# The second half of the row maxima, moved from the second to the fourth position of a hand-ordered attention step

## The chip, the cores and the metric

The kernel runs on one core of a Trainium2 chip. The metric is the device time of one execution in microseconds (us): lower is better. TensorE (PE) does matmuls and transposes, VectorE (DVE) and ScalarE (ACT) read its results from PSUM, GpSimd (POOL) helps on SBUF, and SyncE (SP) issues the DMAs. The engines run on their own and meet through semaphores.

## The reference

Sixteen sequences of 112 tokens of width 256 pass a cross-attention block and then a mixture-of-experts attention block, both with a residual. The change touches only the first of them:

```python
x = x + _L0_xcond_ref(_layernorm(x), ctx_1024, ctx_1024, condB_tau, fside_BxS2_0, ...)
x = x + _L0_ffn_ref(_layernorm(x), ...)

def _L0_xcond_ref(query, key, value, tau, delta, Wq, bq, Wk, bk, Wv, bv, Wo, bo):
    B, S, D, H = (2, 512, 256, 16)
    DK = D // H
...
    scores = jnp.einsum('bhqd,bhkd->bhqk', q, k)
    scores = scores * tau[:, :, None, None] + delta[:, None, None, :]
    scores = scores / jnp.sqrt(jnp.asarray(DK, scores.dtype))
    p_attn = jax.nn.softmax(scores, axis=-1)
    x = jnp.einsum('bhqk,bhkd->bhqd', p_attn, v)
...
    return x @ Wo.T + bo
```

Here there are 16 heads of 16, 112 queries and 375 keys for each of the 16 batch elements.

## The kernel before

Three blocks follow one another: the cross attention (`cross_block`, about the first 416 us), the expert attention (`attend_block`) and the output experts (`output_block`). The change is in the first.

`cross_block` walks over the batch in steps b = -2 to 17. A step has 12 positions `u`, and at each of them every engine has its own list of what it issues there, for several batch elements at once: step b projects k, q and v of element b + 2, computes the scores and row maxima of b + 1, the transposed scores, exponentials and half of the weighted values of b, the other half and the output projection of b - 1, and splits the second layer norm of b - 2. The order on each engine is written out by hand in its `step(b)`; semaphores do the rest.

The softmax needs a maximum per row (query) and head before the exponential. `scores(b + 1, g)` on PE computes plain scores for two heads; `maximum` (L524) on DVE reduces them, and copies four groups at a time into `a_nmd` (L529). There are two halves n = 0 and 1 of four groups each. `max_transpose(b, n)` (L669) turns a half on PE, ACT's `max_high` (L375) makes its rounded high part `a_mr`, DVE's `max_low` (L464) makes `a_mx`, high and low parts interleaved, and SP's `maxima(b, n)` (L210) stacks these as extra rows onto the q operand `a_qst` with two DMAs of 3.5 KB. `scores_t(b, u)` (L680) then computes transposed scores from `a_kst` and `a_qst` with the maximum already subtracted; its u = 0 waits for the first half (`m_in0`), u = 6 for the second (`m_in1`). `softmax` (L400) takes the exponential on ACT two tiles behind.

PSUM bank 4 is shared: the transposes of the layer-normed x (`x_transpose`), of the attention output (`attention_transpose`) and of x2 (`x2_transpose`), all issued by L597, the q projection (L626), and the transposed maxima in a corner of the same bank. The waits in these functions keep them apart in time: a transposed maximum is read by ACT and DVE before the next user of the bank writes.

SP issues all DMAs of this block from one queue, in the order of its own `step(b)`: loads for later steps, `store_x2`, `maxima(b, 1)`, `stack_k` for two halves of k (four DMAs each, L186 and L188), `stack_q` (six DMAs, L204), `store_x1` (L220) and `maxima(b + 1, 0)`. A wait of one of them holds all behind it.

Further names: `k_low` (L457) finishes the low part of k and so frees `stack_k`; `q_scaled` (L474) reads the q projection from bank 4; `attended` (L495, L497) normalises the weighted values into `a_af`, which `attention_transpose` takes; `x2_low` (L519) splits x2; `weighted` is L696, `v_project` and `k_project` are L591, `output_project` is L724.

Of the kernel before, what the change touches and what calls it, by code (L numbers as in the profile page):

```python
# [88 lines left out]
def cross_block(nc, t, dr):  # L89
# [5 lines left out]
    with ExitStack() as ctx:  # L95
# [61 lines left out]
        def _(sp):  # L157
# [67 lines left out]
            def step(b):  # L225
                if has(b + 1):
                    load_values(b + 1)
                if has(b + 3):
                    load_ctx(b + 3)
                    load_x(b + 3)  # L230
                if has(b - 2):
                    store_x2(b - 2)
                if has(b):
                    maxima(b, 1)
                if has(b + 2):
                    stack_k(b + 2, 0)
                if has(b + 2):
                    stack_k(b + 2, 1)
                    stack_q(b + 2)
                if b == B - 2:  # L240
                    sp.wait_ge(s["st_sc"], UN * b)
                    for i in range(N_QKW):
                        sp.dma_start(*qk_piece(t, dr, i)).then_inc(t["qkw_in"][i], 16)
                if has(b - 1):
                    store_x1(b - 1)
                if has(b + 1):
                    maxima(b + 1, 0)
                if has(b):
                    load_residual(b)
# [93 lines left out]
        @block.scalar  # L343
        def _(act):
            a = nc.scalar

            def c_high(b):
                act.wait_ge(s["ctx_in"], 16 * b + 16)
                if b:
                    act.wait_ge(s["vp"], 2 * b)  # L350
                a.copy(ch[:], cst[:]).then_inc(s["c_hi"], 1)

            def x_copy(b):
                act.wait_ge(s["xT"], b + 1)
                if b:
                    act.wait_ge(s["qp"], b)
                a.copy(xt[:], tbank).then_inc(s["xt"], 1)

            def k_high(b, m):
                if b:  # L360
                    act.wait_ge(s[f"k_in{m}"], 64 * b)
                act.wait_ge(s["kp"], KD * b + m + 1)
                a.activation(kh[:, m], PS[:, 6, 0:SKP], ACT.Identity, bias=bk[:, m:m + 1]).then_inc(s["k_hi"], 1)

            def q_high(b):
                act.wait_ge(s["qf"], 2 * b + 2)
                if b:
                    act.wait_ge(s["q_in"], 96 * b)
                a.copy(qh[:], qf[:]).then_inc(s["q_hi"], 1)

            def max_high(b, n):
                act.wait_ge(s["mT"], 2 * b + n + 1)
                if 2 * b + n:
                    act.wait_ge(s["m_lo"], 2 * b + n)
                a.copy(mr[:], PS[0:4 * QUAD, 4, KD * S + n * S:KD * S + n * S + S]).then_inc(s["m_hi"], 1)  # L375

            def weighted_copy(b):
                act.wait_ge(s["pv"], 2 * b + 2)
                if b:
                    act.wait_ge(s["oT"], b)  # L380
                a.copy(od[:], PS[:, 5, 0:4 * S]).then_inc(s["od"], 1)

            def attention_copy(b):
                act.wait_ge(s["aT"], b + 1)
                if b:
                    act.wait_ge(s["op"], b)
                a.copy(at[:], tbank).then_inc(s["at"], 1)

            def x2_high(b):
                act.wait_ge(s["x2T"], b + 1)  # L390
                if b:
                    act.wait_ge(s["x2_out"], 16 * b)
                a.copy(x2s[:, 0], tbank).then_inc(s["x2_hi"], 1)

            def softmax(b, u):
                act.wait_ge(s["st_sc"], UN * b + u + 1)
                n = UN * b + u
                if n >= RING:
                    act.wait_ge(s["pv"], (n - RING) // (UN // 2) + 1)
                a.activation(pf[n % RING][:], PS[0:KC, 2 + n % 2, 0:4 * S], ACT.Exp).then_inc(s["p"], 1)  # L400

            def step(b):
                for u in range(UN):
                    if u == 0 and has(b - 2):
                        x2_high(b - 2)
                    if has(b):
                        softmax(b, u)
                    if u == 1 and has(b):
                        max_high(b, 1)
                    if u == 1 and has(b + 2):  # L410
                        k_high(b + 2, 0)
                        x_copy(b + 2)
                    if u == 2 and has(b - 1):
                        weighted_copy(b - 1)
                    if u == 4 and has(b + 2):
                        q_high(b + 2)
                    if u == 4 and has(b + 2):
                        k_high(b + 2, 1)
                    if u == 6 and has(b - 1):
                        attention_copy(b - 1)  # L420
                    if u == 9 and has(b + 1):
                        max_high(b + 1, 0)
                    if u == 9 and has(b + 3):
                        c_high(b + 3)

            c_high(0)
            act.wait_ge(s["d_q"], 1)
            a.copy(d_hi, d_q).then_inc(s["d_hi"], 1)
            for n in split:
                act.wait_ge(s[n + "_in"], 16)  # L430
                a.copy(flat(w_hi[n]), flat(w_full[n])).then_inc(s["w_hi"], 1)
            act.wait_ge(s["d_out"], 48)
            for b in range(-2, B + 2):
                step(b)

        @block.vector
        def _(dve):
# [93 lines left out]
            def step(b):  # L531
                for u in range(UN):
                    if u == 0 and has(b - 2):
                        x2_low(b - 2)
                    if u in S_AT and has(b + 1):
                        maximum(b + 1, S_AT.index(u))
                    if u == 1 and has(b):
                        max_low(b, 1)
                    if u == 1 and has(b + 2):
                        k_low(b + 2, 0)  # L540
                    if u == 3 and has(b + 2):
                        q_scaled(b + 2)
                    if u == 4 and has(b - 1):
                        attended(b - 1)
                    if u == 4 and has(b + 2):
                        k_low(b + 2, 1)
                    if u == 5 and has(b + 3):
                        stats(b + 3)
                    if u == 7 and has(b + 2):
                        values(b + 2, 0)  # L550
                    if u == 7 and has(b - 1):
                        residual_sum(b - 1)
                    if u == 9 and has(b + 2):
                        values(b + 2, 1)
                    if u == 9 and has(b + 1):
                        max_low(b + 1, 0)
                    if u == 10 and has(b - 1):
                        x2_norm(b - 1)
                    if u == 10 and has(b + 3):
                        norm(b + 3)  # L560
# [22 lines left out]
        def _(pe):  # L583
# [15 lines left out]

            def x_transpose(b):  # L600
                pe.wait_ge(s["xn"], b + 1)
                if has(b - 2):
                    pe.wait_ge(s["m_lo"], 2 * (b - 2) + 2)
                elif b:
                    pe.wait_ge(s["qf"], 2 * b)
                transposed(xn).then_inc(s["xT"], 1)
# [49 lines left out]

            def max_transpose(b, n):
                pe.wait_ge(s["mxd"], 2 * b + n + 1)
                if n:
                    pe.wait_ge(s["m_lo"], 2 * b + 1)  # L660
                    if has(b - 2):
                        pe.wait_ge(s["x2_lo"], b - 1)
                elif has(b - 2):
                    pe.wait_ge(s["at"], b - 1)
                elif b:
# [41 lines left out]

            def attention_transpose(b):
                pe.wait_ge(s["af"], b + 1)
                if has(b + 3):  # L710
                    pe.wait_ge(s["qf"], 2 * (b + 3) + 2)
                elif has(b + 1):
                    pe.wait_ge(s["m_lo"], 2 * (b + 1) + 2)
                else:
                    pe.wait_ge(s["x2_lo"], b)
                transposed(af).then_inc(s["aT"], 1)
# [17 lines left out]
            def step(b):  # L734
                for u in range(UN):
# [3 lines left out]
                        k_project(b + 2, 0)  # L739
                    if u in S_AT and has(b + 1):  # L740
                        scores(b + 1, S_AT.index(u))
                    if u == 1 and has(b):
                        max_transpose(b, 1)
                    if u == 1 and has(b + 2):
                        x_transpose(b + 2)
                    if u == 1 and has(b - 1):
# [4 lines left out]
                        k_project(b + 2, 1)  # L751
                    if u == 3 and has(b - 1):
                        weighted_transpose(b - 1)
                    if u == 5 and has(b - 1):
                        attention_transpose(b - 1)
                    if u == 6 and has(b + 2):
# [702 lines left out]
```

## Time and profile before

| what | before |
|---|---|
| median of 3 runs | 1341.18 us (1336.81 to 1343.9) |
| profiled execution: time, span | 1341.18 us, 1339.2 us |
| busy share of the span: PE, DVE, ACT, POOL | 87%, 70%, 35%, 15% |
| mean granted TensorE clock | 0.950 |

The span runs from the first to the last instruction. In the rows below a line stands for a line of the kernel; a timeline row has start, duration, engine, line, operation, tile written and tile read, and in brackets how long the engine was idle before it and what ended that. SPq is SP's DMA issue. Neighbouring instructions of one line are merged (x2, x4), and the duration is then that of all.

### The profile page before, as it was taken

To read this page: it belongs to the slowest core of one execution; us is meant where nothing else is said; L and a number is where in the kernel's file an instruction comes from. 1 tells how busy PE (TensorE), PEld (TensorE's weight loads), DVE (VectorE), ACT (ScalarE), POOL (GpSimd) and SP (SyncE) were. 2 spreads that over 40 slices of the span, in tenths; PEclk is the share of its full clock that TensorE was granted. 3 is DMA by queue.
4 is the path that set the end of the run, shared out by engine and by line. 5 is a ranking of instruction groups with operands and counts; after the bars stand their busy time and mean duration, and the time that the engine had idled before them with its cause. 6 is when DMAs were issued, how large, how long until landed. Compare 5 with 4: busy or idle time off the path is not lost. (4 is left out here: it accounts for less than half of the span.)

```text
span 1339.2 us, 24150 instructions
## 1 busy us (share of the span) xinstructions
PE 1169.4 (87%) x7888; PEld 975.9 (73%) x7888; DVE 941.0 (70%) x2148; ACT 475.1 (35%) x1139; POOL 196.0 (15%) x178
## 2 busy tenths in 40 slices
PE   3678878787875899999999999999838999999998
PEld 3566767676755678787878787888727888888887
DVE  4666767677744766666666666666559898898897
ACT  1234444444443223232323232323234344344343
POOL 4222323232321300000000000000045000000000
PEclk9888989899987899999999999999959999999999
DMA  6676767666634010101010101010267666666653
GB/s 124 111 108 136 121 130 120 135 119 139 109 111 144 2 38 22 42 19 43 15 43 15 43 15 43 15 43 16 93 230 265 220 198 207 224 204 220 213 195 103
DMA packets 148161, 147.12 MB, mean 110 GB/s; under 512 B 48364, under 2 KB 143232, under 8 KB 147072
## 3 DMA queue, kind: packets, MB, share of 16 engines
q1 hardware_dynamic: 148096, 146.27, 42.1%
q8 instruction: 38, 0.62, 0.2%
q14 instruction: 27, 0.22, 0.1%
HBM read 106.37 MB, written 15.65 MB: 91 GB/s over the span
## 5 line engine op out<-in xcount | busy, mean ns | idle before, releaser
L1357 PE MATMUL ps<-c_ow,c_wh 128*128 (+1 forms) x896 | 326.4, 407 | 36.5 <-DVE c_wl L1306 36.5
L1054 DVE SCALAR_TENSOR_TENSOR b_vacc<-ps,b_gate,b_vacc 112x128 f32<-112x128 f32 x896 | 246.5, 344 | 130.3 <-ACT b_vacc L955 82.7
L1358 PE MATMUL ps<-c_ow,c_wl 128*128 (+1 forms) x896 | 255.9, 286 | 0.0
L1357 PEld LDWEIGHTS ps<-c_ow,c_wh 128*128 128x128 f32 x896 | 173.5, 194 | 81.8 <-issue 38.2
L1135 PE MATMUL ps<-v_hi,b_x2v 128*112 128x512 f32 x640 | 211.3, 399 | 0.0
L1288 ACT CAST c_wh<-ps 128x512 fp32r<-128x512 f32 x224 | 131.1, 588 | 201.0 <-DVE ps L1312 162.5
L524 DVE TENSOR_REDUCE a_nm<-ps 112x2 f32<-112x750 f32 x128 | 119.9, 937 | 103.7 <-PE ps L653 101.7
L1312 DVE TENSOR_TENSOR ps<-c_cx,c_gb 128x512 f32<-128x512 f32 x224 | 170.3, 783 | 19.9 <-DMA c_gb<-gscr 19.8
L1358 PEld LDWEIGHTS ps<-c_ow,c_wl 128*128 128x128 f32 x896 | 174.7, 195 | 0.0
L1306 DVE TENSOR_TENSOR c_wl<-ps,c_wh 128x512 fp32r<-128x512 f32 x224 | 153.7, 688 | 27.0 <-ACT c_wh L1288 18.8
L400 ACT ACTIVATE a_pf<-ps 125x448 f32<-125x448 f32 x192 | 102.3, 542 | 169.8 <-PE ps L680 169.3
L1135 PEld LDWEIGHTS ps<-v_hi,b_x2v 128*112 128x112 f32 x640 | 112.5, 176 | 35.3
L1135 PE MATMUL ps<-v_lo,b_x2v 128*112 128x512 f32 x320 | 127.2, 398 | 0.0
L1135 PE MATMUL ps<-b_late_hi,b_x2v 128*112 128x512 f32 x384 | 124.9, 392 | 0.0
L955 ACT ACTIVATE b_vacc<-ps,b_gate 112x128 f32<-112x128 f32 x128 | 48.1, 377 | 191.1 <-PE ps L1135 191.1
L653 PE MATMUL ps<-a_kst,a_qst 114*112 114x376 f32 x256 | 73.7, 371 | 33.6 <-DVE a_nm L524 33.3
L680 PE MATMUL ps<-a_qst,a_kst 128*125 128x224 f32 x384 | 86.0, 316 | 14.7 <-DMA a_qst<-a_mx 14.2
L900 POOL TENSOR_TENSOR b_att<-b_att,b_rden 112x896 f32<-112x896 f32 x16 | 27.0, 1685 | 466.2 <-DVE b_rden L1036 466.2
L1115 PE MATMUL ps<-b_x2a,b_qk_hi 128*128 128x224 f32 x512 | 88.1, 277 | 0.0
L680 PEld LDWEIGHTS ps<-a_qst,a_kst 128*125 128x125 f32 x384 | 64.8, 202 | 26.4 <-issue 19.5
L1135 PEld LDWEIGHTS ps<-b_late_hi,b_x2v 128*112 128x112 f32 x384 | 67.0, 174 | 22.0
L1115 PEld LDWEIGHTS ps<-b_x2a,b_qk_hi 128*128 128x128 f32 x512 | 79.4, 196 | 0.0
(154 smaller groups left out, 1708.8 us busy)
## 6 DMA issues: line engine op xcount, KB each, us to landing
c_gb<-gscr SPq DMA_DIRECT2D x56, 1024.0 KB, 5.1
a_kst<-a_kh SPq DMA_DIRECT2D x64, 188.0 KB
cscr<-b_cs SPq DMA_DIRECT2D x32, 224.0 KB, 2.5
c_stage<-in_ow SPq DMA_DIRECT2D x7, 1024.0 KB, 9.0
c_cx<-cscr SPq DMA_DIRECT2D x7, 1024.0 KB, 5.9
a_cst<-in_ctxT SPq DMA_DIRECT2D x16, 376.0 KB, 4.1
a_kst<-a_kl SPq DMA_DIRECT2D x32, 188.0 KB
v_lo_full<-in_vw SPq DMA_DIRECT2D x16, 320.0 KB, 3.6
```

The lines of the kernel that those rows point to most:

```text
L400: a.activation(pf[n % RING][:], PS[0:KC, 2 + n % 2, 0:4 * S], ACT.Exp).then_inc(s["p"], 1)
L524: v.tensor_reduce(nm[:, n, :, g % QUAD], PS[0:S, 0:2, 0:SK], AX.X, ALU.max, negate=True).then_inc(s["mx"], 1)
L653: m = mm(PS[0:S, half, 0:SKP], qst[b % 3][0:ROWS_S, g, S * half:S * half + S], kst[b % 3][0:ROWS_S, g], start=True, stop=True)
L680: m = mm(PS[0:KC, 2 + n % 2, j * 2 * S:(j + 1) * 2 * S], kst[b % 3][:, i, KC * c:KC * c + KC], qst[b % 3][:, i], start=True, stop=True)
L1054: ins = v.scalar_tensor_tensor(out=vacc[:, h], in0=PS[0:S, u % 4, k * P:(k + 1) * P], scalar=gate[:, G * odd + h, e:e + 1], in1=vacc[:, h] ...
L1115: m = mm(PS[:, 5 - i % 2, 2 * j * S:2 * (j + 1) * S], l[:, k, c], x2a[:, r, k], start=(n == 0), stop=(n == 5))
L1135: m = mm(PS[0:S, u % 4], x2v[:, l, k], expert_columns(r, k, h, half * 512), start=(n == 0), stop=(n == 5))
L1288: a.copy(wh[q][:], w[q]).then_inc(s["w_hi"], 1)
L1306: v.tensor_tensor(wl[q][:], w[q], wh[q][:].bitcast(F32), ALU.subtract).then_inc(s["w_lo"], 1)
L1312: v.tensor_tensor(w[q], spread(cx[slot][:, h], 1, 2), gb[odd][:, 2 * q:2 * q + 2], ALU.mult).then_inc(s["w"], 1)
L1357: mm(PS[:, 4 + 2 * slot + i], wh[q][:, e, r], ow[:, he], start=(first and e == 0), stop=False, skip_group_check=True)
L1358: m = mm(PS[:, 4 + 2 * slot + i, 0:D], wl[q][:, e, r], ow[:, he, 0], start=False, stop=False, skip_group_check=True)
```

## The change

`max_transpose(b, 1)` on PE moves from u = 1 to the end of u = 3; `max_high(b, 1)` on ACT from u = 1 to u = 4, behind `q_high`; `max_low(b, 1)` on DVE from u = 1 to u = 4, between `attended(b - 1)` and `k_low(b + 2, 1)`. SP issues `maxima(b, 1)` behind `stack_k(b + 2, 0)` instead of ahead of it. The waits that guard bank 4 follow the new order: `x_transpose(b + 2)` waits for the first maxima of b and for `x2_low(b - 2)`, no longer for the second maxima; `max_transpose(b, 1)` waits for `q_scaled(b + 2)`; and `attention_transpose(b - 1)` for the second maxima. No operation is added or dropped.

```diff
--- before.py
+++ after.py
@@ SP step
                 if has(b - 2):
                     store_x2(b - 2)
+                if has(b + 2):
+                    stack_k(b + 2, 0)
                 if has(b):
                     maxima(b, 1)
-                if has(b + 2):
-                    stack_k(b + 2, 0)
@@ ACT step
                         softmax(b, u)
-                    if u == 1 and has(b):
-                        max_high(b, 1)
...
                     if u == 4 and has(b + 2):
                         q_high(b + 2)
+                    if u == 4 and has(b):
+                        max_high(b, 1)
@@ DVE step
-                    if u == 1 and has(b):
-                        max_low(b, 1)
...
                     if u == 4 and has(b - 1):
                         attended(b - 1)
+                    if u == 4 and has(b):
+                        max_low(b, 1)
@@ x_transpose(b)
                 pe.wait_ge(s["xn"], b + 1)
+                if has(b - 4):
+                    pe.wait_ge(s["x2_lo"], b - 3)
                 if has(b - 2):
-                    pe.wait_ge(s["m_lo"], 2 * (b - 2) + 2)
+                    pe.wait_ge(s["m_lo"], 2 * (b - 2) + 1)
@@ max_transpose(b, n)
-                if n:
-                    pe.wait_ge(s["m_lo"], 2 * b + 1)
-                    if has(b - 2):
-                        pe.wait_ge(s["x2_lo"], b - 1)
+                if n and has(b + 2):
+                    pe.wait_ge(s["qf"], 2 * (b + 2) + 2)
+                elif n:
+                    pe.wait_ge(s["x2_lo"], b - 1)
@@ attention_transpose(b)
                 pe.wait_ge(s["af"], b + 1)
-                if has(b + 3):
-                    pe.wait_ge(s["qf"], 2 * (b + 3) + 2)
-                elif has(b + 1):
+                if has(b + 1):
                     pe.wait_ge(s["m_lo"], 2 * (b + 1) + 2)
@@ PE step
-                    if u == 1 and has(b):
-                        max_transpose(b, 1)
...
                     if u == 3 and has(b - 1):
                         weighted_transpose(b - 1)
+                    if u == 3 and has(b):
+                        max_transpose(b, 1)
```

## Rows read from the trace of the kernel before

**Rows 1.** The cores: span and mean granted clock.
```profile
core 0: 1339.2 us, clock 0.950
```
**Rows 2.** Waits of PE's matmuls, eleven steps: total us, times, longest.
```profile
PE ps L653 <- DVE a_nm L524: 22.4, 33, 0.8
PE ps L597 <- DVE a_mx L464: 13.2, 11, 1.3
...
PE ps L680 <- DMA a_qst<-a_mx: 3.8, 6, 0.9
```
**Rows 3.** Timeline of step b = 10, end of u = 0 and u = 1.
```profile
286.68 0.39 DVE L519 TENSOR_TENSOR a_x2s<-ps,a_x2s 128x224 fp32r<-128x224 f32 x1
...
287.71 0.50 PE L653 MATMUL ps<-a_kst,a_qst 114*112 114x376 f32 x2
...
288.05 0.26 PE L669 MATMUL ps<-ident,a_nmd 112*16 112x112 f32 x1
...
289.10 0.31 DVE L464 SCALAR_TENSOR_TENSOR a_mx<-a_mr,a_keep_hi,ps 16x112 fp32r<-16x112 f32 x1
...
289.56 0.38 PE L597 MATMUL ps<-ident,a_xn 112*128 112x112 f32 x2 [1.25 <-DVE a_mx L464]
```
**Rows 4.** Timeline of the same step, u = 4 to 6.
```profile
295.50 0.58 ACT L363 ACTIVATE a_kh<-ps,a_bk 128x376 fp32r<-128x376 f32 x1
...
296.28 0.42 DVE L497 TENSOR_TENSOR a_af<-ps,a_rs 112x256 f32<-112x256 f32 x1
...
296.62 0.60 DVE L457 SCALAR_TENSOR_TENSOR a_kl<-ps,a_bk,a_kh 128x376 fp32r<-128x376 f32 x1
...
296.76 0.41 PE L597 MATMUL ps<-ident,a_af 112*128 112x112 f32 x2
...
296.94 0.46 PE L680 MATMUL ps<-a_qst,a_kst 128*125 128x224 f32 x2
```
**Rows 5.** Timeline of the same step, SP's queue and DVE from u = 6 on.
```profile
297.25 0.55 SPq L186 DMA_DIRECT2D a_kst<-a_kh  x1
...
300.41 0.94 DVE L524 TENSOR_REDUCE a_nm<-ps 112x2 f32<-112x750 f32 x1 [0.16 <-PE ps L653]
...
304.24 0.31 DVE L464 SCALAR_TENSOR_TENSOR a_mx<-a_mr,a_keep_hi,ps 16x112 fp32r<-16x112 f32 x1
...
304.70 1.34 SPq L210 DMA_DIRECT2D a_qst<-a_mx  x2
```
**Rows 6.** Timeline: two hand-offs of the first maxima, b = 9 and b = 15.
```profile
259.61 0.31 DVE L464 SCALAR_TENSOR_TENSOR a_mx<-a_mr,a_keep_hi,ps 16x112 fp32r<-16x112 f32 x1
...
260.88 1.35 SPq L210 DMA_DIRECT2D a_qst<-a_mx  x2
...
263.46 0.45 PE L680 MATMUL ps<-a_qst,a_kst 128*125 128x224 f32 x2 [0.76 <-DMA a_qst<-a_mx]
...
389.50 0.32 DVE L464 SCALAR_TENSOR_TENSOR a_mx<-a_mr,a_keep_hi,ps 16x112 fp32r<-16x112 f32 x1
...
389.84 1.28 SPq L210 DMA_DIRECT2D a_qst<-a_mx  x2
...
392.35 0.67 PE L680 MATMUL ps<-a_qst,a_kst 128*125 128x224 f32 x4 [0.46 <-DMA a_qst<-a_mx]
```
**Rows 7.** Two stretches (PE, PEld, DVE, ACT, POOL busy, clock, DMA); `x_transpose`, b = 11, 12.
```profile
104.00:105.00 1.00, 1.00 (x6) 0.99 (x5) 0.00 (x0) 0.12 (x1) 0.00 (x0) 0.50 0.68 225
...
329.00:330.00 1.00, 1.00 (x5) 1.00 (x4) 0.61 (x3) 0.44 (x1) 0.00 (x0) 0.50 0.66 130
...
310.65 0.38 PE L597 MATMUL ps<-ident,a_xn 112*128 112x112 f32 x2 [1.25 <-DVE a_mx L464]
...
333.03 0.38 PE L597 MATMUL ps<-ident,a_xn 112*128 112x112 f32 x2 [1.16 <-DVE a_mx L464]
```
**Rows 8.** Timeline of step b = 15, u = 4 to 6.
```profile
398.69 0.42 DVE L497 TENSOR_TENSOR a_af<-ps,a_rs 112x256 f32<-112x256 f32 x1
...
399.35 0.46 PE L680 MATMUL ps<-a_qst,a_kst 128*125 128x224 f32 x2
```

## The prediction

> **What bounds the kernel now.** The page and the cores [rows 1] give one core, a span of 1339.2 us inside a profiled execution of 1341.18 us, which is also the median of the three runs, so the sum below is made against 1341.2 and needs no correction. No engine is full over the span, so I did not reason from busy shares but from the waits of the stage that the change touches, the cross-attention stage, which fills about the first 416 us with one step per batch element. There TensorE (PE) executes one written-out order and every step looks like its neighbours. The view of PE's waits over eleven steps [rows 2] shows what PE stands still for: VectorE's row maxima (2.0 us a step), the bounce of the second maxima through ScalarE and VectorE at `u` = 1 (13.2 us in 11 waits, 1.2 us each), and the landing of the first maxima at `u` = 0 (3.8 us in 6 waits). PE is in order, so a wait at its head delays everything behind it. That makes PE's order the clock of the stage, and I costed the change by walking through one step of it. The step taken is b = 10, between the `x_transpose` rows at 289.56 and 310.65 us: 21.09 us, with no other disturbance [rows 3, 7].
>
> **What is removed at u = 1.** Today PE ends the first scores, issues `max_transpose(b, 1)` at 288.05, and cannot issue `x_transpose(b + 2)` before 289.56, because that waits for `max_low(b, 1)`, which ends at 289.41 [rows 3]. After the change `x_transpose` waits for the split of `x2` of two steps back, over at 286.68 + 0.39 = 287.07 [rows 3], and for the first maxima, done a step earlier. So it starts where `max_transpose` starts today, at 288.05: everything behind it moves up by 1.51 us. The transpose itself returns at `u` = 3, where it waits for the scaled q; PE's next matmul starts a few hundredths after such a small one, for which I charge 0.05. Net, PE reaches `u` = 4 about 1.46 us earlier. If x2's split were late the gain would be smaller by just that; the cover is 288.05 - 287.07 = 0.98 us.
>
> **What is added at u = 4 to 6.** The second maxima now start a round trip late: ScalarE's copy comes behind `q_high`, VectorE's `max_low` comes behind `attended(b - 1)`, then SP issues two DMAs, and `scores_t(b, 6)` on PE needs them landed. Today's clock for this place: `q_high` has made way for the next ScalarE instruction at 295.50, the normalised output `a_af` ends at 296.28 + 0.42 = 296.70, the next VectorE instruction starts at 296.62, `attention_transpose` at 296.76 and `scores_t(b, 6)` at 296.94 [rows 4]. Shifted up by 1.46, `max_low` starts at 295.16 and, at 0.31 us [rows 3], ends at 295.47; ScalarE's copy was ready before. The bound from the other side would be that `max_low` finds its input late; ScalarE's place at 295.50 - 1.46 = 294.04 leaves a full us, so I use 295.47. `attention_transpose` now also waits for it: 295.5 instead of 295.3, of no account, because what follows waits longer.
>
> The price of the DMA hand-off is in the trace, at the first maxima, the same two issues by the same line: `max_low` ends at 389.50 + 0.32, SP issues at 389.84, PE starts at 392.35, having waited 0.46; and in the other example issue at 260.88, PE at 263.46, having waited [rows 6]. So 0.02 to 0.03 us to the issue and 2.51 to 2.58 us from there to the matmul: 2.6 us. `scores_t(b, 6)` therefore starts at 295.47 + 2.6 = 298.07 against 296.94 today: each step is 1.13 us longer, the 1.46 gained less a stall of 2.6. Fourteen steps (b = 0 to 13) have both sides: +15.8 us. Behind the stalled `scores_t(b, 6)` on PE are the value projections, the output projection and all later scores, so VectorE runs dry and cannot work ahead.
>
> **The last two steps** (b = 14, 15) have no `x_transpose`, so nothing is gained at `u` = 1. In b = 15 `a_af` ends at 398.69 + 0.42 = 399.11, `max_low` then ends about 399.5, landed 402.1, against `scores_t` at 399.35 [rows 8]: +2.8 us. For b = 14 I take the same: together +5.5.
>
> **What SP's order gives back.** SP now issues the early k rows before the second maxima, which costs nothing: they go out as soon as their half of k is split. But it issues the maxima ahead of the late k rows and the six q rows. Today that chain runs from 297.25 to 304.70 [rows 5], 7.45 us, and the first maxima of the next element wait behind it: in the example the queue is late by 260.88 - 259.92 = 0.96 us [rows 6]. In the new order the chain starts at 295.5 with 1.34 us of maxima in front, and is through at about 295.5 + 1.4 + 7.45 = 304.35, while the next `max_low(b + 1, 0)` is due at 304.55 + 1.13 = 305.7 [rows 5]. So SP has slack where it had none, and the 3.8 us of PE's waits for that landing [rows 2] should go. The Trainium skill (Perfetto Trace Analysis, What "DMA-bound" means) counts the issuing engine's sequencer as a resource of its own that can bound a stage, as SP's back-to-back rows here do today; by that reading a queue with one more transfer ahead of its burst loses rather than wins, which is a rival below. The sum so far: 15.8 + 5.5 - 3.8 = +17.5.
>
> **The clock.** PE's granted clock falls to 0.50, the 1.2 GHz level, in seven stretches between 103 and 332 us, of which the first and the last stand in [rows 7], each at the end of a step, just after PE has been thinly used while it waits for maxima. Such a stretch costs about 22.38 - 21.09 = 1.29 us, by the step from 310.65 to 333.03 that holds the last of them [rows 7] and waits nowhere else. The change takes one gap away beside them (u = 1) and makes a longer thin patch at u = 4 to 6, with 2.1 us of full stop. From below: all seven vanish, -9.0. From above: one in each of 14 steps, +18.1. The patch is nearest to the one at the step's end, where 7 of 12 steps fall, which would be 14 x 7/12 x 1.29 = +10.5; the removed gap works the other way, so I take half, +5.
>
> **Sum:** 1341.2 + 17.5 + 5 = 1363.7, say 1364 us.
>
> **The rivals.**
> *The wait is hidden (the other side).* If the maxima had landed before PE wants them, all of the gain at `u` = 1 would stay: -14 x 1.46 - 3.8 = -24, 1317 us. It decides at `max_low(b, 1)` ending by 296.94 - 1.46 - 2.6 = 292.9. Against it: VectorE gets to it only after `a_af`, 2.6 us later. Chance 0.04.
> *The delay is absorbed.* PE waits 2.0 us a step for VectorE's row maxima [rows 2]; if a VectorE that has caught up shortened these by 1.13, only the last two steps would remain: 5.5 - 3.8 = +1.7, 1343 us. Against it: the row maximum after the stall starts only 0.16 us after it could [rows 5], so VectorE is fed by PE there, and the later waits come after it. Chance 0.08.
> *The queue becomes the bound.* If SP's chain came out later than 305.7, the first maxima would land late in every step; a further 1 us in 14 steps gives about 1378. For it: the chain's length varies, late by 0.96 us in one step [rows 6] and by 304.70 - 304.55 = 0.15 in another [rows 5]. Against it: 1.3 us of slack. Chance 0.07.
> *The clock falls in every step.* The stop at `u` = 5 to 6 is longer than any PE takes today in such a step; one low stretch each gives 1341.2 + 17.5 + 18.1 = 1377. For it: today thinner use is followed by 0.50 in 7 of 12 steps. [...] Chance 0.15.
> *The change does not free u = 1*, because x2's split or the scaled q turns up late: the 1.46 is lost too, 1341.2 + 17.5 + 20.4 = 1379 or more. Against it: the 0.98 us of cover. Chance 0.03.
>
> **How the numbers follow.** The forecast (slower by the stall, some more low clock) has 0.63, and its time is the prediction. Range: from all low stretches gone, 1341.2 + 17.5 - 9.0 = 1350, to the cases of one in each step and of the queue, 1377 and 1378, with 1379 as its end. It leaves out the hidden and the absorbed wait and what lies beyond 1379, less than 2 in 10. A half per cent, 6.7 us, is about what this measurement can tell from no change. Slower by more: 0.63 + 0.07 + 0.15 + 0.03 = 0.88, less 0.01 for the forecast's low end; within: 0.08; faster: 0.04, and 0.01 for what I do not see.
>
> **What would show it.** Right: `x_transpose` following the scores at `u` = 1 without a wait; a new wait of PE for the landing of the maxima at `scores_t(b, 6)`, near 2.4 us, in every step; steps of about 22.2 us where the clock stays up; few waits for that landing at `u` = 0. Wrong: `scores_t(b, 6)` waiting under 1 us, or the waits for row maxima shrinking by as much as the new wait.

## The result and the profile after

| | before | after |
|---|---|---|
| median of 4 runs each, same chip | 1341.77 us (1336.81 to 1343.9) | 1361.31 us (1358.48 to 1364.38) |
| profiled execution, its span, granted clock | 1341.18, 1339.2, 0.950 | 1359.2, 1357.3, 0.941 |

The change makes the kernel slower: after takes 1.0151 times the time of before, interval [1.0114, 1.0188], which is 19.5 us. In after the lines lie 2 lower in the file: `scores` is L655, `max_transpose` L671, `scores_t` L682; L597, L524, L464, L497, L363 and SP's lines are as they were.

The cores' view of after, against [rows 1]:
```profile
core 0: 1357.3 us, clock 0.941
```
PE's waits over eleven steps of after, from `x_transpose` of b = 2 to that of b = 13, as in [rows 2]: total us, times, longest.
```profile
PE ps L682 <- DMA a_qst<-a_mx: 23.0, 11, 2.1
PE ps L655 <- DVE a_nm L524: 22.4, 33, 0.8
PE ps L597 <- DVE a_x L515: 6.9, 11, 0.6
PE ps L597 <- DVE a_mx L464: 3.8, 11, 0.3
```
The 13.2 us that `x_transpose` waited at `u` = 1 are gone; the 3.8 left on that line belong to `attention_transpose` at `u` = 5, a third of a microsecond each. In their place `scores_t` waits for a landing 11 times, 2.1 us each time. The waits for row maxima are what they were, 22.4 us in 33.

The timeline of one step of after (b = 8: start, duration, engine, what; in brackets the idle time before and who ended it), against [rows 3 to 5]:
```profile
251.16 0.38 DVE L519 TENSOR_TENSOR a_x2s<-ps,a_x2s 128x224 fp32r<-128x224 f32 x1
...
251.64 0.50 PE L655 MATMUL ps<-a_kst,a_qst 114*112 114x376 f32 x2
...
251.99 0.35 PE L597 MATMUL ps<-ident,a_xn 112*128 112x112 f32 x2
...
258.15 0.56 ACT L363 ACTIVATE a_kh<-ps,a_bk 128x376 fp32r<-128x376 f32 x1
...
258.79 0.42 DVE L497 TENSOR_TENSOR a_af<-ps,a_rs 112x256 f32<-112x256 f32 x1
...
259.13 0.31 DVE L464 SCALAR_TENSOR_TENSOR a_mx<-a_mr,a_keep_hi,ps 16x112 fp32r<-16x112 f32 x1
...
259.47 1.36 SPq L210 DMA_DIRECT2D a_qst<-a_mx  x2
...
259.59 0.38 PE L597 MATMUL ps<-ident,a_af 112*128 112x112 f32 x2 [0.34 <-DVE a_mx L464]
...
262.06 0.45 PE L682 MATMUL ps<-a_qst,a_kst 128*125 128x224 f32 x2 [2.09 <-DMA a_qst<-a_mx]
...
266.96 0.94 DVE L524 TENSOR_REDUCE a_nm<-ps 112x2 f32<-112x750 f32 x1 [4.24 <-PE ps L655]
...
270.79 0.31 DVE L464 SCALAR_TENSOR_TENSOR a_mx<-a_mr,a_keep_hi,ps 16x112 fp32r<-16x112 f32 x1
...
271.12 1.35 SPq L210 DMA_DIRECT2D a_qst<-a_mx  x2
...
273.70 0.45 PE L682 MATMUL ps<-a_qst,a_kst 128*125 128x224 f32 x2
```
Read it downwards. `x_transpose` follows the scores at 251.99 with nothing in brackets. `max_low(b, 1)` comes right behind `a_af`, ends at 259.44, SP issues at 259.47, and `scores_t(b, 6)` starts at 262.06 after 2.09 us of standstill. VectorE then runs dry for 4.24 us before the row maximum at 266.96. The first maxima of the next step, ready at 271.10, are issued at 271.12 and have landed when PE wants them: no bracket at 273.70.

The stretch behind that stop, in windows (us, then busy time of PE, PEld, DVE, ACT, POOL, granted clock, share of the DMA engines, GB/s), against [rows 7]:
```profile
259.00:260.00 1.00, 0.63 (x4) 0.20 (x2) 1.00 (x4) 0.14 (x1) 1.00 (x2) 1.00 0.20 24
260.00:261.00 1.00, 0.00 (x0) 0.00 (x0) 0.90 (x2) 0.00 (x0) 0.92 (x3) 1.00 0.08 26
...
263.00:264.00 1.00, 1.00 (x7) 1.00 (x7) 0.00 (x0) 0.33 (x2) 0.34 (x1) 0.50 1.02 129
...
266.00:267.00 1.00, 1.00 (x14) 0.72 (x16) 0.04 (x1) 0.39 (x1) 0.00 (x0) 1.00 1.21 100
```
PE stands still, comes back, and runs at the 1.2 GHz level from about 262.5 to 266: seven instructions of PE fall into a microsecond there and 14 when the clock is back (they are not all of the same kind). Also to be seen: when the maxima are issued the DMA engines are nearly idle (0.20, then 0.08).

The same columns by stage, the eleven steps and then the last three, before:
```profile
106.82:354.88 248.06, 201.22 (x2090) 168.25 (x2091) 175.91 (x353) 107.75 (x242) 72.39 (x88) 0.94 0.68 126
354.88:415.27 60.39, 45.43 (x518) 35.79 (x519) 28.86 (x64) 22.92 (x52) 12.79 (x18) 0.88 0.38 92
```
and after:
```profile
109.34:371.13 261.79, 205.68 (x2091) 177.43 (x2090) 172.96 (x352) 105.09 (x243) 72.07 (x88) 0.92 0.65 120
371.13:439.13 68.00, 47.27 (x520) 36.70 (x518) 29.81 (x66) 23.55 (x55) 12.76 (x18) 0.85 0.37 90
```
So the eleven steps grew by 13.7 us and the last three by 7.6; what lies before them (106.82 against 109.34) by 2.5; and what lies behind, 1339.2 - 415.27 = 923.9 against 1357.3 - 439.13 = 918.2, shrank by 5.8. The change doesn't touch that last part. Together +18.1, the difference of the spans. Read from the mean clock, twice the shortfall is the time at the lower level: 2 x 0.06 x 248.06 = 30 us of the eleven steps before, in seven stretches, and 2 x 0.08 x 261.79 = 42 us after, in thirteen, at least one in each step. The stretches of before are not all alike: three of its seven are twice as long as the others (103.5 to 110.5, 171.75 to 178.75 and 240 to 247 us), so that in single lengths before holds about nine in these eleven steps and after thirteen.

### The profile page after: what moved, and what is told of

Same layout as the page of the kernel before. It is cut to its first block and busy times, and to the rows that moved or that the text cites. A ratio compares the mean times of both kernels' runs of the same rounds, so it can differ in the third digit from the quotient of the medians.

```text
span 1357.3 us, 24150 instructions
## 1 busy us (share of the span) xinstructions
PE 1170.1 (86%) x7888; PEld 982.7 (72%) x7888; DVE 937.8 (69%) x2148; ACT 471.1 (35%) x1139; POOL 195.5 (14%) x178
## 5 line engine op out<-in xcount | busy, mean ns | idle before, releaser
L1357 PE MATMUL ps<-c_ow,c_wh 128*128 (+1 forms) x896 | 322.0, 403 | 35.8 <-DVE c_wl L1306 35.8
L524 DVE TENSOR_REDUCE a_nm<-ps 112x2 f32<-112x750 f32 x128 | 119.8, 936 | 131.3 <-PE ps L655 129.6
L682 PE MATMUL ps<-a_qst,a_kst 128*125 128x224 f32 x384 | 86.5, 317 | 43.1 <-DMA a_qst<-a_mx 42.9
L682 PEld LDWEIGHTS ps<-a_qst,a_kst 128*125 128x125 f32 x384 | 64.9, 203 | 56.6 <-issue 49.0
L655 PE MATMUL ps<-a_kst,a_qst 114*112 114x376 f32 x256 | 71.6, 362 | 36.4 <-DVE a_nm L524 34.3
```

Of the source, the lines that this page charges most:

```text
L524: v.tensor_reduce(nm[:, n, :, g % QUAD], PS[0:S, 0:2, 0:SK], AX.X, ALU.max, negate=True).then_inc(s["mx"], 1)
L655: m = mm(PS[0:S, half, 0:SKP], qst[b % 3][0:ROWS_S, g, S * half:S * half + S], kst[b % 3][0:ROWS_S, g], start=True, stop=True)
L682: m = mm(PS[0:KC, 2 + n % 2, j * 2 * S:(j + 1) * 2 * S], kst[b % 3][:, i, KC * c:KC * c + KC], qst[b % 3][:, i], start=True, stop=True)
L1357: mm(PS[:, 4 + 2 * slot + i], wh[q][:, e, r], ow[:, he], start=(first and e == 0), stop=False, skip_group_check=True)
```

## The experiments

Theory 1 is that of the prediction: PE stops for the landing of the second maxima, and the clock falls behind the stop. Its rivals are that the order on SP does it, or the clock alone. Each run is given as its median and its ratio to runs of before on the same chip; the ratio of after itself is 1.0151.

**`no_landing` and `no_landing_sp`: take the late landing away.** The second maxima's rows are filled from a constant tile of -20, so these two kernels leave out the true maximum of the second half; the rows then wait for no second `max_low`, only for that of the first half. The second of the two also issues them ahead of the first half of the k rows, with a wait (not shown) that keeps them off a buffer still in use.
```diff
             def maxima(b, n):
-                sp.wait_ge(s["m_lo"], 2 * b + n + 1)
+                if n:
+                    sp.wait_ge(s["m_lo"], 2 * b + 1)
...
+                source = flat_mx if n else mx[0]
@@ SP step, no_landing_sp only
-                if has(b + 2):
-                    stack_k(b + 2, 0)
                 if has(b):
                     maxima(b, 1)
+                if has(b + 2):
+                    stack_k(b + 2, 0)
```


> The changed kernel, but SP fills the second half's maximum rows from a constant tile of -20 as soon as it gets to them, instead of from the second maxima (a constant shift in place of the maximum; everything else is still computed, the second maxima too). Theory 1, the landing of the second maxima is what the change costs: the wait of 2.1 us at u = 6 goes in 14 steps, 2.5 us in the last two, and with it the low-clock stretches that follow it (14 x 1.3 us); some 7 stretches at the step's end come back (+9). 1361 - 29 - 5 - 18 + 9 = about 1318 us. Theory 2, another wait stands right behind it (second half of k, the new wait of attention_transpose): PE stops at u = 6 all the same, and the time stays above 1345 us.

Measured: 1342.01 us, ratio 1.0036 [0.9973, 1.01]. Between the two, and the trace says why. The constant rows, issued right behind the k rows, and the matmul that needs them:
```profile
251.30 1.35 SPq L216 DMA_DIRECT2D a_qst<-a_flat_mx  x2
...
256.72 0.45 PE L689 MATMUL ps<-a_qst,a_kst 128*125 128x224 f32 x2 [1.59 <-DMA a_qst<-a_flat_mx]
```
From issue to matmul it is 5.42 us, where after has 2.59. So this run took the dependence away and kept a landing wait. The second run removes that too.

> no_landing with the constant rows issued ahead of stack_k(b + 2, 0) instead of behind it (the second half still gets a constant instead of its maximum). Theory 1, no_landing kept a stop at u = 6 only because its rows stood behind the k rows in the queue: now no stop, 1361 - 29 - 5, and some 9 us less of low clock, about 1318 us. Theory 2, the stop at u = 6 has another cause (the second half of k, attention_transpose): 1335 us or more, PE still waiting before u = 6 or at the value projections.

Measured: 1317.35 us, ratio 0.9835 [0.9788, 0.9881], where 1318 was expected. PE's waits for a landing between 100 and 360 us:
```profile
PE ps L691 <- DMA a_qst<-a_mx: 6.0, 10, 1.1
```
They are those of the first maxima; at `u` = 6 nothing is waited for. Against after the run saves 1.0151 - 0.9835, 3.2% or 42 us: the late landing of the second maxima, with the clock that falls behind it, costs about that much and turns the gain of `u` = 1 into a loss. The other order on SP, the second thing that this run changes, can't be the gain by itself: with the landing kept it loses, as the next run shows.

**`after_sp` and `sp_only`: SP's order by itself.** The first is after with SP's old order, the second is before with SP's new order.
```diff
@@ SP step, after_sp
-                if has(b + 2):
-                    stack_k(b + 2, 0)
                 if has(b):
                     maxima(b, 1)
+                if has(b + 2):
+                    stack_k(b + 2, 0)
```


> The changed kernel with SP's order alone put back: maxima(b, 1) ahead of stack_k(b + 2, 0), so that the first half of the k rows now waits for the late maxima. Theory 1, the swap in SP's order is what keeps the late maxima affordable: 2.4 us more of issues and the k rows' transfer come between the second maxima and the first maxima of the next element, which then land 1 to 3 us late in every step, 1375 to 1400 us. Theory 2, SP and its transfers have slack enough: 1361 us as with the whole change.

Measured: 1413.17 us, ratio 1.0577 [1.0536, 1.0618]. The direction expected by the first theory was right, its size of 1375 to 1400 us too small. PE's waits for landings between 50 and 420 us:
```profile
PE ps L682 <- DMA a_qst<-a_mx: 62.7, 27, 7.3
```
against 41.1 us in 19 waits in after over the same stretch. Held behind the late maxima, all k rows and q rows go out in one burst, and the first maxima behind them are late as well, with 4.0 to 5.7 us from issue to matmul where the second maxima still take 2.5.

> The kernel before with SP's order alone changed: stack_k(b + 2, 0) ahead of maxima(b, 1); the maxima stay at u = 1. Theory 1, SP's order is worth something only together with the later maxima: SP's late rows are still gated by the second half of k, so the chain to the first maxima is as long as before; 1341 us, within 0.3%. Theory 2, the swapped order itself frees the queue: the 3.8 us of waits for the first maxima go, 1337 us, with hardly any such wait in the trace.

Measured: 1347.62 us, ratio 1.0082 [1.0025, 1.014]. Both theories missed. With the k rows ahead the second maxima now land late in the old place. Issue and matmul of one step:
```profile
250.64 1.36 SPq L210 DMA_DIRECT2D a_qst<-a_mx  x2
...
255.60 0.45 PE L680 MATMUL ps<-a_qst,a_kst 128*125 128x224 f32 x2 [0.66 <-DMA a_qst<-a_mx]
```
This is 4.96 us, for the same two issues. The swap isn't a gift of its own, as the prediction's 3.8 us may suggest: with the early maxima of before it loses 0.8%, with the late ones of after it saves the 4.3% above.

**`warm`: is it the clock alone?** After, with 14 thrown-away matmuls on PE while it would stand still.
```diff
+            def keep_busy(b):
+                pe.wait_ge(s["k_lo"], 2 * b + 2)
+                for _ in range(14):
+                    mm(PS[0:KC, 6, 0:D], ch[:, 0, 0:KC], w_hi["wv"][:, 0], start=True, stop=True)
@@ PE step, u == 5, behind attention_transpose
+                    if u == 5 and has(b) and has(b + 2):
+                        keep_busy(b + 2)
```


> The changed kernel with 14 matmuls of 256 columns added on PE at u = 5 behind attention_transpose (their result is thrown away, each overwrites the last), which fill about 1.6 of the 2.1 us that PE stands still. Theory 1, the low clock behind the stop is a cost of its own, 1.3 us in each step: the clock stays up at u = 6, steps of about 22.3 instead of 23.6 us, 1361 - 14 x 1.3 = 1343 us, if the stretches do not come back at the step's end, 1352 if half of them do. Theory 2, the low clock costs nothing because later waits take it up: 1361 us, or a little more for the added work.

Measured: 1353.53 us, ratio 1.0119 [1.0064, 1.0173]. Two windows of one step, at `u` = 6 and at its end:
```profile
187.00:188.00 1.00, 1.00 (x11) 1.00 (x10) 0.21 (x2) 0.78 (x2) 0.55 (x1) 1.00 1.00 208
...
198.00:199.00 1.00, 1.00 (x6) 1.00 (x5) 0.09 (x1) 0.00 (x0) 0.00 (x0) 0.50 0.26 91
```
The clock stays up where it fell in after, and falls at the end of the step instead: nine stretches between 109 and 371 us against thirteen. The eleven steps of this run:
```profile
106.62:363.03 256.41, 221.26 (x2245) 190.63 (x2244) 173.42 (x352) 105.81 (x243) 72.45 (x88) 0.94 0.68 124
```
The lower level takes 2 x 0.06 x 256.41 = 31 us here, as much as in before (30), and `scores_t(b, 6)` starts 2.60 us after the issue (183.96 to 186.56), as in after, so the added matmuls don't hold it up. Yet the steps are 8.4 us longer than in before: the clock alone is not the cause. Against after, 5.4 us go with 11 us less of low clock, about the 1352 that the first theory had for half of the stretches coming back. But that is one trace of each, and the interval of the run overlaps that of after, so the price of the clock isn't isolated by it.

**`values_first`: fill the stop with work.** After, with the value projections ahead of `scores_t(b, 6)` on PE.
```diff
-                    if u == 6 and has(b + 2):
+                    if u == 5 and has(b + 2):
                         v_project(b + 2, 0)
...
```


> The changed kernel with the first two value projections on PE at u = 5, ahead of scores_t(b, 6), where PE stands still for the landing. Theory 1, the stop is empty time that real work can fill: 1.4 us less per step where nothing else stands behind it, but the output projection must wait for ScalarE's copy behind the exponential of u = 6, so at full clock only 0.4 us; with the low clock gone or not 1341 to 1355 us. Theory 2, the whole stop is taken up by that copy: 1361 us.

Measured: 1344.3 us, ratio 1.0044 [1.0024, 1.0064], within what was expected. PE's waits between 100 and 360 us:
```profile
PE ps L724 <- ACT a_at L387: 9.6, 11, 0.9
PE ps L682 <- DMA a_qst<-a_mx: 4.1, 11, 0.4
```
The landing is waited for 0.4 us instead of 2.1; part comes back as a wait of 0.9 us of the output projection (L724) for ScalarE's copy. The low clock is back to seven stretches. Most of the loss of 19.5 us is gone by moving work that exists, but the kernel isn't ahead of before.

**`early_max`, `early_max_sp`: a place where the maxima are not late.** `max_transpose(b, 1)`, `max_high` and `max_low` go to `u` = 2 and `q_project` to the end of `u` = 3, and the waits that guard bank 4 follow (not shown); SP's order is as in after, then as in before.
```diff
@@ PE step
-                    if u == 2 and has(b + 2):
-                        q_project(b + 2)
+                    if u == 2 and has(b):
+                        max_transpose(b, 1)
...
-                    if u == 3 and has(b):
-                        max_transpose(b, 1)
+                    if u == 3 and has(b + 2):
+                        q_project(b + 2)
@@ early_max_sp also takes SP's order of after_sp
```


> The changed kernel with the second maxima at u = 2 (max_transpose behind the scores there, waiting for the copy of x out of the bank), and q_project moved behind weighted_transpose at u = 3, waiting for the maxima; attention_transpose waits for the scaled q again. x_transpose stays free of the maxima. Theory 1, the change was right to free u = 1 and lost on where it put the maxima: the landing is over before u = 6, 1.46 us gained in each of 14 steps, 1341 - 20 = 1321 us, 1317 if the queue also loses its lateness. Theory 2, PE simply meets the bank's next guard (q_project waiting for the maxima, the scores for VectorE) and the gain turns into another wait: 1335 to 1345 us.

Measured: 1342.41 us, ratio 1.0053 [0.9978, 1.0127], within the 1335 to 1345 us of the second theory. One step's issue and matmul, and the windows between:
```profile
247.00 1.36 SPq L210 DMA_DIRECT2D a_qst<-a_mx  x2
...
251.37 0.45 PE L684 MATMUL ps<-a_qst,a_kst 128*125 128x224 f32 x2 [1.41 <-DMA a_qst<-a_mx]
```
```profile
247.00:248.00 1.00, 1.00 (x9) 0.89 (x7) 0.67 (x3) 0.45 (x1) 0.00 (x0) 1.00 1.14 180
248.00:249.00 1.00, 0.14 (x2) 0.07 (x1) 1.00 (x3) 1.00 (x4) 0.49 (x1) 1.00 0.89 114
249.00:250.00 1.00, 0.93 (x4) 0.40 (x4) 0.97 (x4) 0.34 (x1) 1.00 (x3) 1.00 0.26 31
250.00:251.00 1.00, 0.00 (x0) 0.00 (x0) 0.90 (x3) 0.00 (x0) 0.92 (x3) 1.00 0.05 14
```
`max_low` ends at 245.81 here, 3.57 us behind `x_transpose` (242.24), where after needs 7.45. Of these 3.9 us the maxima lose 1.2 in SP's queue behind the k rows (issue at 247.00) and 1.8 on the way: they leave while the DMA engines are full (1.14, 0.89) and take 4.37 us, in the other steps that wait 4.31 to 5.51, where after takes 2.58 to 2.61 in every step. PE still stops, and goes on 9.13 us behind `x_transpose` where after needs 10.07 and before needs 8.89 from the same place: the gain has turned into another wait.

> early_max with SP's order put back: maxima(b, 1) ahead of stack_k(b + 2, 0). In early_max the second maxima were ready in time but their transfers were issued behind four k-row transfers and landed 4.4 us after the issue. Theory 1, the place in the queue alone ate the gain: issued at once, they land 2.6 us later, before u = 6; the waits of 1.2 to 1.8 us there go, 1339 - 14 x 1.46 = about 1319 us. Theory 2, the clock or another wait takes it back: 1335 us or more.

Measured: 1351.26 us, ratio 1.0098 [1.0063, 1.0134]: not the 1319 of the first theory, but the 1335 or more that the second had for the clock or another wait. The wait at `u` = 6 is gone, but the first maxima are late in its place:
```profile
243.45 1.35 SPq L210 DMA_DIRECT2D a_qst<-a_mx  x2
...
248.74 0.73 PE L684 MATMUL ps<-a_qst,a_kst 128*125 128x224 f32 x2 [2.32 <-DMA a_qst<-a_mx]
```
They are issued 0.02 us after they are ready, so SP isn't late; it is the landing, 5.29 us, behind a burst of k and q rows that SP issued from 233 to 242 us. The eleven steps show the clock beside it:
```profile
108.18:371.91 263.73, 208.10 (x2091) 177.04 (x2090) 175.89 (x352) 105.67 (x243) 72.38 (x88) 0.86 0.72 120
```
The lower level takes 2 x 0.14 x 263.73 = 74 us of them, more than in any run above but `after_sp`; in `early_max` the clock is 0.93 over 249.44 us, which makes about 35. Which share of the 14 us between the two is the wait's and which the clock's these runs don't separate.

**`early_max_act`, `both_act`: another queue.** `early_max` with the second maxima issued by ScalarE, then the first maxima too.
```diff
@@ ScalarE step
+                    if u == 3 and has(b):
+                        maxima(act, b, 1)
...
@@ ScalarE step, both_act only
+                    if u == 10 and has(b + 1):
+                        maxima(act, b + 1, 0)
@@ SP step: the calls of maxima that ScalarE took over are left out
```


> early_max with the two transfers of the second maxima issued by ScalarE behind its exponential at u = 3, so that they stand in a queue of their own; SP's order is stack_k for both halves, stack_q, store_x1 and the first maxima. Theory 1, in early_max the second maxima, and in early_max_sp the first, were late only because they stood behind the k and q rows in SP's queue: the waits at u = 6 go and those at u = 0 stay as in the kernel before, 1339 - 14 x 1.46 = about 1319 us. Theory 2, the transfers of the rows themselves fill the DMA engines, so a second queue lands no sooner, or ScalarE loses what SP gains: 1335 us or more.

> early_max_act with the first maxima of the next element issued by ScalarE too, behind its exponential at u = 10. Theory 1, they also overtake the k and q rows: fewer waits at u = 0 than in early_max_act, about 1313 us. Theory 2, they were waiting for VectorE and the fixed 2.6 us, not for the queue, and ScalarE's two issues (1.3 us) delay the last exponential: no faster than early_max_act, 1319 us or more.

Measured: 1345.87 us, ratio 1.006 [1.0023, 1.0098], and 1341.31 us, ratio 1.0042 [1.0005, 1.008]. The second maxima in ScalarE's own queue, in `both_act`:
```profile
245.14 1.27 ACTq L160 DMA_DIRECT2D a_qst<-a_mx  x2
...
250.10 0.45 PE L684 MATMUL ps<-a_qst,a_kst 128*125 128x224 f32 x2 [0.86 <-DMA a_qst<-a_mx]
```
4.96 us, with nothing ahead of them in that queue; this is the shortest of the eleven steps, the longest takes 6.53. PE's landing waits between 50 and 420 us are 35.5 and 32.9 us, in 20 waits each, against 30.7 in 19 in `early_max`, from which these runs differ by the issuer: nothing is won by it, as the second theory of each had it. The Trainium skill (DMA: Bandwidth & Descriptors, Issuing engines are not separate DMA queues) says that transfers started by different engines run on the same 16 DMA engines and mix there, so that a second issuer saves only issue time. These rows agree: the issue comes 0.03 us after the maxima are ready instead of 1.2, and the landing is no shorter.

**`late_values`, `late_loads`: thin out the DMA engines.** `early_max` with the load of the experts' value weights moved behind the maxima, then the context load too.
```diff
@@ SP step
-                if has(b + 1):
-                    load_values(b + 1)
...
                     maxima(b, 1)
+                if has(b + 1):
+                    load_values(b + 1)
```


> early_max with the load of the expert values for the next step (320 KB) moved in SP's order from the start of the step to behind maxima(b, 1). Theory 1, the DMA engines are the limit between u = 0 and u = 6: with 320 KB less ahead of the k rows these and the second maxima land about 0.9 us sooner, and the wait at u = 6 falls from 1.4 to about 0.5 us, some 12 us less than early_max, 1328 us. Theory 2, the small pieces of the k rows set the landing, whatever goes ahead of them: 1340 us as early_max.

> late_values with the load of the context for three steps on (376 KB) moved there too. Theory 1: 2 us less of transfers ahead of the k rows, no wait at u = 6, and about 1320 us, unless the 700 KB then push the late k and q rows so far that the first maxima land late at u = 0. Theory 2, as for late_values: 1340 us, with the waits at u = 6 as in early_max or moved to u = 0.

Measured: 1386.51 us, ratio 1.0403 [1.0338, 1.0468], and 1360.58 us, ratio 1.0186 [1.0119, 1.0253]: every expectation missed. In `late_values`:
```profile
245.18 1.35 SPq L210 DMA_DIRECT2D a_qst<-a_mx  x2
246.57 0.60 SPq L223 DMA_DIRECT2D v_lo_full<-in_vw  x1
...
252.11 0.73 PE L684 MATMUL ps<-a_qst,a_kst 128*125 128x224 f32 x2 [3.30 <-DMA a_qst<-a_mx]
```
The landing takes 6.93 us although the load is issued behind it; in `late_loads` one of them takes 5.97. In `early_max`, without the load behind, it was 4.31 to 5.51. How a later issue holds up an earlier one was not settled, nor whether that is the whole cause: what goes ahead differs too. These two runs show that a transfer close behind has to be counted, and no more.

## Why the prediction was right, point by point

The forecast, slower by a stall at `u` = 6 with some low clock, 1364 us, came out as 1361.3. The stall was right in mechanism and size, the order on SP in size; the term of the clock met its size by luck. Its steps:

- **`u` = 1 is freed: right.** `x_transpose` starts 0.35 us behind the scores (251.64 to 251.99) where it took 1.85 before, 1.50 gained against 1.51 predicted. x2's split was over at 251.54, so the cover held, with 0.45 us left of the 0.98.
- **The second maxima: right.** Predicted was `max_low` ending 295.47 - 288.05 = 7.42 us behind `x_transpose`; measured 7.45. Behind it the hand-off took 2.62 us (259.44 to 262.06) against 2.6. From the place behind the first scores (288.05 before, 251.99 after) to `scores_t(b, 6)` it is 10.07 us instead of 8.89, +1.18 against +1.13.
- **The delay is not absorbed: right.** The waits for row maxima did not shrink by a tenth of a microsecond, and `no_landing_sp` shows that the landing is what the gain was lost to: without it the run takes 0.9835 of before, where the prediction's rival of the hidden wait had 1317 us, 0.982 of before.
- **SP's order gives back 3.8: right for this change, with half its reason.** The waits at `u` = 0 are gone, all eleven landing waits are at `u` = 6. But the step took the swap for slack in SP's queue. `after_sp` shows that without it the change costs a further 1.0577 - 1.0151, 4.3% or 57 us, and `sp_only` that by itself it loses: what counts in these runs is whether the maxima meet the k and q rows on the DMA engines.
- **The last two steps: about right.** With b = 13 the prediction has 1.1 + 5.5 = 6.6 us; the last three steps took 7.6.
- **The clock: the size was met by luck, the mechanism was held at 0.15.** The term was +5, half of 14 x 7/12 stretches, some steps with one and some without. What happened is the rival: the clock falls in every step, and none of the eleven took less than 23.4 us, so the 22.2 us named for steps at full clock can't be seen. Yet its price is not the rival's. In the eleven steps 13.7 us less 11 x 1.18 for the stall and plus the 3.8 given back leaves 4.5 us, which in proportion is 5.7 for fourteen. The rival's 1377 was wrongly worked out: it charged one stretch to each of 14 steps, 14 x 1.29 = 18.1, on top of a time that held seven already; seven more give 9.0, and 1341.2 + 17.5 + 9.0 = 1368. Even that counts too many, as three of the seven were double: in single lengths the eleven steps rose from about nine to thirteen, and 4 x 1.29 = 5.2 us is close to the 4.5 left. So the rival, worked out in this way, comes to nearly the same time as the forecast. This is argued from the difference of two traces, and the four runs of before alone lie 7 us apart; `warm` moved the stretches and did not isolate their price.
- **Not in the sum.** The later stages came out 5.8 us shorter in the profiled execution of after, which the change gives no reason for. Without it the steps of the prediction add to 23.9 us by the trace, against 22.5 predicted.

## What to carry to other kernels

A wait removed from an in-order engine is a gain only if the result it waited for isn't wanted later than it now arrives: follow the moved work to its next consumer and compare the two lengths there (1.5 us gained, 2.6 us lost). If the consumer must wait, put ready work of the same engine ahead of it, as `values_first` does. Place a small hand-off by DMA by what the DMA engines carry when it is issued, just before it and (as far as the last two runs show) just behind it, and not by its place in the queue alone.

## What the runs showed of the hardware that was not expected

- The same two small issues take 2.58 to 2.61 us from issue to the matmul that waits where the DMA engines are nearly idle (share 0.20 and 0.08 in after), 4.0 to 5.7 behind k and q rows (`early_max`, `sp_only`, `early_max_sp`, `no_landing`), 5.0 to 6.5 from ScalarE's queue in their midst (`both_act`), and 6.1 to 6.9 with a load issued behind them (`late_values`). In `early_max` the mean share of the engines is down to 0.26 and 0.05 for the last 2 us before the matmul, so the landing is reported some 2 us after most of their work is done; whether a single engine is still at work then, the share doesn't tell.
- Keeping PE busy through the stop, with 1.9 us of thrown-away matmuls, did not keep the clock up for the step: the stretch at 1.2 GHz came some ten microseconds later, at the thin end of the step.
